# Another order of the engines' pieces in a pipelined FFN-attention-FFN kernel

## The diff under test

The pieces themselves stay as they are. Each engine's list of pieces in a round is put in another order, and the table of bank uses follows it. On DVE, `lower_parts` stands before `route`, `normalise(0)` before `keep`, and `global_probs` after the maxima of block 3. On PE, `experts(f, 3)` and `logits(c, 3)` and `(c, 4)` stand before `global_logits` and `values`, and the logits of stage b are spread otherwise. On POOL, `combine_all(f, 2)` stands before the first `rsqrt`.

```diff
--- before.py
+++ after.py
@@ -77,12 +77,12 @@
 
 
 USES = {
-    "T": "b_nt a_xt e_xt g_gate b_lg g_loc c_ot0 g_gmt a_bias e_bias c_ot1 c_ot2 c_ot3 b_pgt b_vg".split(),
-    "Y0": "b_q f_exp2 b_v0 f_exp3 a_exp0 a_exp1 a_exp2 a_exp3 e_exp0 e_exp1 c_wo0 c_wo1 c_wo2 c_wo3".split(),
-    "Y1": "b_k f_exp2 b_v1 f_exp3 c_bt0 a_exp0 a_exp1 a_exp2 a_exp3 e_exp0 e_exp1 c_bt1 c_bt2 c_bt3".split(),
-    "O": "c_o0 c_o1 c_o2 c_o3 b_mt0 b_mt1".split(),
-    "S0": "c_s0 c_s2 c_s4 b_s0 c_s6 b_s2 b_s4 b_s6".split(),
-    "S1": "c_s1 c_s3 c_s5 b_s1 c_s7 b_s3 b_s5 b_s7".split(),
+    "T": "b_nt a_xt e_xt g_gate b_lg c_ot0 g_loc g_gmt a_bias e_bias c_ot1 c_ot2 c_ot3 b_pgt b_vg".split(),
+    "Y0": "b_q f_exp2 f_exp3 b_v0 a_exp0 a_exp1 a_exp2 a_exp3 e_exp0 e_exp1 c_wo0 c_wo1 c_wo2 c_wo3".split(),
+    "Y1": "b_k f_exp2 f_exp3 b_v1 c_bt0 a_exp0 a_exp1 a_exp2 a_exp3 e_exp0 e_exp1 c_bt1 c_bt2 c_bt3".split(),
+    "O": "c_o0 c_o1 c_o2 b_mt0 c_o3 b_mt1".split(),
+    "S0": "c_s0 c_s2 c_s4 b_s0 b_s2 c_s6 b_s4 b_s6".split(),
+    "S1": "c_s1 c_s3 c_s5 b_s1 b_s3 c_s7 b_s5 b_s7".split(),
 }
 
 
@@ -518,12 +518,11 @@
 
             def body(r):
                 p, a, b, d, e, f = (s in r.stages for s in "pabdef")
+                if f:
+                    combine_all(r, "f", 2)
                 if p:
                     rsqrt(r, 0, "p")
-                if r.i == 0:
-                    second_buffers()
                 if f:
-                    combine_all(r, "f", 2)
                     combine_all(r, "f", 3)
                 if a:
                     combine(r, 0)
@@ -535,6 +534,8 @@
                     combine_all(r, "e", 1)
                 if a:
                     rsqrt(r, 1, "a")
+                if r.i == 0:
+                    second_buffers()
                 if b:
                     add_bias(r)
                 if a:
@@ -747,87 +748,85 @@
                     turn(r, 0, "a_xt", "a")
                 if b:
                     q_k(r)
-                if c:
-                    weigh(r, 0)
                 if f:
                     experts(r, 1, "f", 2)
                 if e:
                     turn(r, 2, "e_xt", "e")
                 if c:
+                    weigh(r, 0)
                     weigh(r, 1)
                 if g:
                     gate(r)
-                if b:
-                    values(r)
-                if c:
-                    logits(r, "c", 3)
-                if b:
-                    global_logits(r)
                 if f:
                     experts(r, 1, "f", 3)
                 if c:
+                    logits(r, "c", 3)
                     logits(r, "c", 4)
+                if b:
+                    global_logits(r)
+                    values(r)
+                if c:
+                    weighed_turned(r, 0)
+                    weigh(r, 2)
+                    weigh(r, 3)
                 if g:
                     locations(r)
                 if c:
-                    weigh(r, 2)
-                    weighed_turned(r, 0)
-                    weigh(r, 3)
                     logits(r, "c", 5)
+                    out_turned(r, 0)
+                if b:
+                    logits(r, "b", 0)
                 if g:
                     gates_turned(r)
                 if c:
-                    out_turned(r, 0)
+                    weigh(r, 4)
                 if a:
                     bias(r, 0, "a")
                     experts(r, 0, "a", 0)
                 if b:
-                    logits(r, "b", 0)
+                    logits(r, "b", 1)
+                    logits(r, "b", 2)
+                if c:
+                    weigh(r, 5)
+                if a:
+                    experts(r, 0, "a", 1)
                 if e:
                     bias(r, 1, "e")
                 if a:
-                    experts(r, 0, "a", 1)
-                if c:
-                    weigh(r, 4)
-                if b:
-                    logits(r, "b", 1)
-                if a:
                     experts(r, 0, "a", 2)
+                if b:
+                    logits(r, "b", 3)
                 if c:
                     logits(r, "c", 6)
-                    weigh(r, 5)
                 if a:
                     experts(r, 0, "a", 3)
-                if b:
-                    logits(r, "b", 2)
-                if c:
-                    logits(r, "c", 7)
                 if e:
                     experts(r, 1, "e", 0)
                 if c:
+                    logits(r, "c", 7)
+                if b:
+                    logits(r, "b", 4)
+                if c:
                     weighed_turned(r, 1)
                 if b:
-                    logits(r, "b", 3)
+                    maxima_turned(r, 0)
                 if e:
                     experts(r, 1, "e", 1)
-                if c:
+                if b:
+                    logits(r, "b", 5)
+                if c:
+                    weighed_turned(r, 2)
                     weigh(r, 6)
-                if b:
-                    logits(r, "b", 4)
-                if c:
                     weigh(r, 7)
-                    weighed_turned(r, 2)
+                    out_turned(r, 1)
                     project(r, 0)
-                if b:
-                    logits(r, "b", 5)
-                    maxima_turned(r, 0)
-                if c:
-                    out_turned(r, 1)
                     weighed_turned(r, 3)
+                    project(r, 1)
+                if b:
+                    logits(r, "b", 6)
+                if c:
                     out_turned(r, 2)
-                    project(r, 1)
-                if b:
-                    logits(r, "b", 6)
+                if b:
                     logits(r, "b", 7)
                 if c:
                     out_turned(r, 3)
@@ -966,35 +965,36 @@
                     evacuate(r, "T", "e_xt", xt[1][:, :], T[:, :])
                 if f:
                     scale_experts(r, 1, "f", 2)
+                if c:
+                    exp(r, 2)
                 if g:
                     gate_exp(r)
                 if c:
-                    exp(r, 2)
-                if b:
-                    values(r)
-                if c:
                     pair(r, 0)
-                    exp(r, 3)
+                if f:
+                    scale_experts(r, 1, "f", 3)
                 if r.i == 0:
                     upper_experts()
-                if f:
-                    scale_experts(r, 1, "f", 3)
-                if b:
-                    global_exp(r)
+                if c:
+                    exp(r, 3)
+                if e:
+                    upper_tokens(r, 1, "e")
+                if b:
+                    values(r)
                 if c:
                     exp(r, 4)
+                    pair(r, 1)
+                    exp(r, 5)
                 if g:
                     evacuate(r, "T", "g_gmt", gmt[:, :], T[0:ROUTES, 0:P])
-                if c:
-                    pair(r, 1)
+                if b:
+                    global_exp(r)
+                if c:
                     evacuate(r, "Y1", "c_bt0", bt[0][:, :], Y1[:, 0:P])
-                    exp(r, 5)
+                if a:
+                    scale_experts(r, 0, "a", 0)
                 if b:
                     global_tokens(r)
-                if a:
-                    scale_experts(r, 0, "a", 0)
-                if e:
-                    upper_tokens(r, 1, "e")
                 if a:
                     scale_experts(r, 0, "a", 1)
                     scale_experts(r, 0, "a", 2)
@@ -1003,11 +1003,11 @@
                 if a:
                     scale_experts(r, 0, "a", 3)
                 if c:
-                    exp(r, 7)
+                    pair(r, 2)
                 if e:
                     scale_experts(r, 1, "e", 0)
                 if c:
-                    pair(r, 2)
+                    exp(r, 7)
                 if e:
                     scale_experts(r, 1, "e", 1)
                 if c:
@@ -1277,64 +1277,64 @@
                 p, g, a, b, c, d, e, f = (s in r.stages for s in "pgabcdef")
                 if p:
                     statistics_x(r)
+                if b:
+                    lower_parts(r)
                 if f and r.halved("f"):
                     combine_half(r, "f", 2)
                 if g:
                     route(r)
-                if b:
-                    lower_parts(r)
-                if g:
                     choose(r)
                 if b:
                     global_shift(r)
+                if c:
+                    normalise(r, 0)
                 if f and r.halved("f"):
                     combine_half(r, "f", 3)
                 if a:
                     lower_tokens(r, 0, "a")
                 if g:
                     keep(r)
-                if c:
-                    normalise(r, 0)
+                if e:
+                    lower_tokens(r, 1, "e")
                 if r.i == 0:
                     lower_experts()
                 if b:
```

(115 more changed lines are left out.)

## The computation

```python
x = x + 0.5 * ffn(layernorm(x))      # 8 experts, 128x128 each, top-1 gate
x = x + attn(layernorm(x))           # 16 heads of 16 channels
x = x + 0.5 * ffn(layernorm(x))

# ffn: probs = softmax(xt @ wg); idx = argmax(probs); a token is kept if its place
#      in its expert's queue is below the capacity of 512
#      y = sum_e gate[t, e] * (xt @ W[e].T + b[e])
# attn: q, k, v = x @ w_qkv; a window of 64 keys around each query (softmax),
#       plus softmax over every 64th key; then @ w_out + b_out
```

## Baseline

| | |
|---|---|
| median of 3 runs | 427.28 us |
| the profiled execution's own time | 430.66 us |
| its span | 428.9 us |
| PE busy | 354.5 us (83%) |
| DVE busy | 326.4 us (76%) |
| ACT busy | 248.9 us (58%) |
| POOL busy | 176.2 us (41%) |
| mean granted clock of PE | 0.938 of full speed |
| chain that ended last | PE 47%, DVE 20%, ACT 19% |

### Profiler output for the unedited kernel

One profiled execution on the slowest core, in us unless ns is written; L12 is line 12 of the kernel. 1 busy time (PEld: TensorE's weight loads), 2 busy tenths in 40 slices (PEclk: granted clock), 3 DMA queues, 4 the chain that ended last, 5 costly groups with the idle time before them and its releaser, 6 DMA issues.

```text
span 428.9 us, 11659 instructions
## 1 busy us (share of the span) xinstructions
PE 354.5 (83%) x4419; PEld 241.4 (56%) x4419; DVE 326.4 (76%) x969; ACT 248.9 (58%) x600; POOL 176.2 (41%) x255
## 2 busy tenths in 40 slices
PE   0393685989798999899989998999999989799673
PEld 0222434856675576557755775576757676656420
DVE  6555679588947996999699969895889589845563
ACT  0332531765465749675976587668767786257233
POOL 4534034015210664367345825481547252213225
PEclk9996876899979999999999999999899999889979
DMA  5800393060024000610061006000520060000000
GB/s 170 180 29 0 119 226 73 20 173 28 4 82 134 4 3 6 188 50 3 5 190 50 3 6 189 27 3 3 161 57 3 5 190 26 5 2 28 0 26 26
DMA packets 26780, 26.76 MB, mean 62 GB/s; under 512 B 3940, under 2 KB 22436, under 8 KB 26724
## 3 DMA queue, kind: packets, MB, share of 16 engines
q1 hardware_dynamic: 26724, 26.01, 22.1%
HBM read 17.09 MB, written 8.91 MB: 61 GB/s over the span
## 4 chain that ended last, share of the span: by engine, by line
PE 47%; DVE 20%; ACT 19%; issue 5%; DMA 5%; POOL 1%; SPq 1%; ACTq 0%; POOLq 0%; DVEq 0%
PE bank_S L689 8%; ACT scaled L876 7%; PE bank_Y L623 5%; PE bank_T L611 4%; PE bank_Y L625 4%; PE bank_Y L624 4%; PE bank_O L708 4%; PE bank_T L579 4%; DVE rmax L1227 4%; ACT pr L891 3%; PE bank_T L650 2%; ACT xt L860 2%; ACT q L915 2%; PE bank_T L569 2%; PE bank_Y L641 2%
## 5 line engine op out<-in xcount | busy, mean ns | idle before, releaser
L876 ACT ACTIVATE scaled<-bank_Y,gms 128x128 f32<-128x128 f32 x336 | 94.2, 395 | 54.7 <-PE bank_Y L625 54.7
L689 PE MATMUL bank_S<-qx,ks 114*128 114x128 f16 (+1 forms) x1024 | 79.3, 227 | 8.5 <-DVE rmax L1227 3.8
L1227 DVE TRANSPOSE_TENSOR_REDUCE rmax<-bank_S 128x32 f32<-128x1024 f32 x64 | 79.2, 1241 | 1.6 <-PE bank_S L689 0.7
L689 PEld LDWEIGHTS bank_S<-qx,ks 114*128 114x128 f16 (+1 forms) x1024 | 67.0, 102 | 22.0 <-DVE rmax L1227 4.7
L891 ACT ACTIVATE pr<-bank_S 128x1024 f32<-128x1024 f32 x64 | 66.0, 1033 | 19.1 <-PE bank_S L689 17.9
L486 POOL TENSOR_TENSOR twos<-scaled 128x256 f32<-128x256 f32 x32 | 23.9, 746 | 84.8 <-ACT scaled L876 84.8
L472 POOL TENSOR_TENSOR rstd<-ve,mhalf 128x4 f32<-128x4 f32 x24 | 24.4, 1015 | 79.4 <-DVE ve L1056 79.4
L623 PE MATMUL bank_Y<-we_hi,xt_lo 128*128 128x512 f16 x128 | 51.7, 404 | 5.8 <-DVE odd L1156 2.1
L624 PE MATMUL bank_Y<-we_hi,xt_hi 128*128 128x512 f16 x128 | 51.5, 402 | 0.0
L625 PE MATMUL bank_Y<-we_lo,xt_hi 128*128 128x512 f16 x128 | 51.2, 400 | 0.0
L502 POOL TENSOR_TENSOR fours<-scaled 128x512 f32<-128x512 f32 x20 | 26.1, 1305 | 37.1 <-ACT scaled L876 37.1
(11 more groups left out here) (117 smaller groups left out, 715.4 us busy)
## 6 DMA issues: line engine op xcount, KB each, us to landing
ks<-k_parts SPq DMA_DIRECT2D x16, 384.0 KB, 5.2
k_parts<-k SPq DMA_DIRECT2D x8, 432.0 KB, 2.7
q_parts<-q SPq DMA_DIRECT2D x8, 384.0 KB, 2.4
qx<-q_parts SPq DMA_DIRECT2D x16, 192.0 KB
x<-in_x SPq DMA_DIRECT2D x8, 256.0 KB, 3.0
out<-y SPq DMA_DIRECT2D x8, 256.0 KB, 2.4
ks<-in_k_rows SPq DMA_DIRECT2D x2, 768.0 KB
qx<-in_q_rows SPq DMA_DIRECT2D x2, 768.0 KB
```

Of the source, the lines that this page charges most:

```text
L689: last = nc.tensor.matmul(bank[s][:, c * P:(c + 1) * P], ks[pb][0:rows, c, n % 2, (n // 2) * P:(n // 2 + 1) * P], qx[pb][0:rows, c, :, n * ...
L876: last = nc.scalar.activation(scaled[f][:, t % 2, slot, :], bank[n][:, (e - first) * P:(e - first + 1) * P], ACT.Copy, scale=gms[:, t, f, ...
L1227: nc.vector.tensor_reduce(rmax[:, n // 4, :, n % 4, :], bank[s][:, :].rearrange("p (h v q) -> p h v q", v=2, q=32), AX.X, ALU.max, apply_t ...
```

## A guess before measuring

PE was taken to bound the kernel; its waits saved in about eight rounds gave 16.6 us at most, of which about 6.5 us was taken, DVE's own savings not added. Forecast 420.8 us, range 412.0 to 430.5 us.

## Measured

Change in run time: +1.8%.

The changed kernel is slower. The ratio to the kernel before is 1.0183, with a 95% interval of 1.0131 to 1.0236: 434.7 us beside 426.9 us. Its four executions took 432.16, 437.36, 438.72 and 440.48 us, at mean granted clocks of 0.942, 0.923, 0.920 and 0.916; the ratio rests on the fast runs, here the first two. All four lie above those of the kernel before (425.87 to 427.83 us). The profiled execution is the one of 437.36 us, with a span of 435.6 us. The one profiled before took 430.66 us, with a span of 428.9 us, more than any of the timed ones.

The account below looks back on a forecast made before the run.

Parts of the forecast that it names:

- the order matters less in the rounds at the ends: Rounds at both ends of the kernel: the order of pieces was said to matter less there; no time was given.
- PE bounds the kernel: Middle rounds: PE is nearly always busy, so time is gained only where PE itself stops waiting.
- DVE's idle time can take the subtractions: DVE ahead of the gate's maxima: its idle 1.94 us takes the subtractions and kge, removing PE's 1.35 us wait.
- The wait of 0.72 us ahead of the transpose of gm_all: PE in the round shown: this wait stands behind DVE, and part of its 0.72 us should go.
- Less than half of the 2.07 us per round is kept: About eight rounds: engines leaving one wait run into the next, so about 6.5 us of at most 16.6 us is taken.
- Eight rounds bring it, 16.6 us at most: PE's two waits saved in about eight rounds: 8 x 2.07 = 16.6 us at most.
- The strongest way to a slower kernel: Bank S0, b_s2 before c_s6: stage c's exponentials wait for DVE's maxima, gates come later; 0.9 us in eight rounds, 434.5 us.

## Looking back

### Why the prediction missed

The prediction took the loss of PE's waits in a full round, multiplied it by eight rounds, kept less than half, and put the rounds that fill the pipeline at nothing. The runs split the result in two. With the new order in the rounds from 4 on alone the kernel took 417.2 us, 9.4 us less than before. The new order in the rounds before that cost 17.5 us, from 417.2 to 434.7 us (give or take 3.7 us). The step that failed is that the order matters less in the rounds at the ends.

The main cause shown in these rounds is the place of block 0 of stage b. In rounds 1 to 3 the second FFN's stage f has no batch, so PE lacks its experts to run while the parts of q and k travel to DRAM and back, and the new order puts block 0's logits, which need them, ahead of the first FFN's bias and experts. In the profiled execution PE waited 9.2 us for the stacked keys there, in three waits, against 0.6 us before; some 2.4 us of that, by an estimate, are a write of q's parts that took longer than usual in this one execution. In round 3 PE ran the work behind a 4.39 us wait at 1.2 GHz. With block 0 alone (its logits and its maximum) put back in those rounds the kernel took 428.2 us instead of 434.7 us, so this one move costs 6.5 of the 17.5 us (give or take 2.5 us), and most of what the changed kernel is slower than the kernel before (426.9 us). With the whole second half of those rounds put back it took 424.9 us, and with all of the old order there 417.2 us.

Point by point:

- *PE bounds the kernel, and DVE's idle time can take the subtractions.* This held. In full rounds the wait of 1.35 us for kge is gone, and q's subtraction, in the mean of all rounds, takes 688 ns instead of 1099 ns. With only that move made, in rounds 4 and later, the kernel took 420.7 us, 5.9 us less than before, and rounds 5 and 6 were 1.6 us shorter.
- *The wait of 0.72 us ahead of the transpose of gm_all goes in part.* It went whole in the full rounds of the changed kernel. It needed more than lower_parts: with that move alone it stayed at 0.72 us.
- *Less than half of the 2.07 us per round is kept, since engines run into the next wait.* Too low. Rounds 4, 5 and 6 became 2.5, 1.5 and 1.9 us shorter. PE's idle time fell by 1.1 us per round, a little over half of the 2.07 us, and new waits did come, as for the products that DVE combines (up to 0.7 us a round). The other 0.8 us are a term that the sum did not have: PE's busy time. It fell above all in the matmuls that weigh the values (4.51 instead of 5.07 us per round) and in the logits (8.98 instead of 9.32 us), which stand in longer runs in the new order; with `lower_parts` moved alone both stayed at 5.07 and 9.32 us.
- *Eight rounds bring it, 16.6 us at most.* Wrong. The two waits add up to 5.4 and 3.5 us in the whole kernel before, 8.9 us, in PE's waits (total, times, longest):

```profile
PE bank_T L650 <- DVE kge L1193: 5.4, 5, 1.4
...
PE bank_T L602 <- DVE ol L1244: 3.5, 5, 0.7
```

In rounds 1 to 3 before the change POOL has no sums, q's subtraction takes 0.68 to 0.69 us, and PE waits for kge only once, 0.9 us in round 1. The gain in the rounds from 4 on came out at 9.4 us, more than the 6.5 us forecast, from fewer rounds and more per round.
- *In the rounds at the ends the order matters less.* This is the step that failed, and it turned the sign: a term put at nothing measured 17.5 us. In the profiled executions the changed kernel was 18.7 us later by the end of round 3. An order tuned to a full round leans on pieces that are absent there. The prediction did not look for what PE would run ahead of block 0 without stage f's experts.
- *The strongest way to a slower kernel: the exponentials wait behind maxima in bank S0, 0.9 us in each of eight rounds, 434.5 us.* The time came out at 434.7 us, but not this way, and the near match is chance: the full rounds are shorter, and PE's waits for the gates (gm_all) sum to 3.8 us beside 3.9 us before. The nearest to it arose in round 2, where PE waited 2.20 us for block 3's maximum in bank S1, with DVE's combine in front of it.

The moved memsets are a smaller cause. The change also puts POOL's two memsets for the second buffers later in round 0. There they start together with DVE's layer norm, and one of its eight instructions took 4500 ns against a median of 334 ns. DVE's group in that stretch (minimum, median and maximum), and POOL's instructions:

```profile
L1078 DVE TENSOR_SCALAR xn<-x,mv,rstd x8: 328/334/4500, 35.9 to 41.6; 128x128 f32<-128x128 f32 x8
```

```profile
35.79 1.06 POOL L462 MEMSET va<- 128x1152 f32 x1
36.78 3.51 POOL L463 MEMSET qx<- 96x4096 f32 x1
```

PE then waited 10.5 us for the layer norm instead of 6.3 us; in the kernels that have the memsets back in their old place the wait is 6.3 us again. Of these 4.2 us the kernel before spent 1.6 us in another place: there the memsets ran beside the gate, where DVE's conversion of the chosen experts took 1.77 us, and it takes 0.18 us in the changed kernel. DVE's and POOL's instructions before the change, and then DVE's after it:

```profile
16.66 1.77 DVE L1111 CAST hotb<-hot 128x32 bf16<-128x32 f32 x1
```

```profile
14.89 3.51 POOL L463 MEMSET qx<- 96x4096 f32 x1
```

```profile
16.66 0.18 DVE L1111 CAST hotb<-hot 128x32 bf16<-128x32 f32 x1
```

Memsets and gate's maxima put back together were worth 1.8 us (428.2 to 426.4 us) on top of block 0 and 2.5 us (424.9 to 422.4 us) on top of the whole second half of the early rounds. Each is about as large as its interval, and the two moves were not run apart.

Left open: the last 5.2 us (417.2 against 422.4 us), between kernels that differ in the first half of the early rounds, and how much of the total is the lower clock. The changed kernel alone took 432.16 us at a mean clock of 0.942 and 437.36 us at 0.923, and with the old order in rounds 1 to 3 round 3 took 45.14 us at 0.92 in one execution and 43.60 us at 0.96 in another. In round 2 busy time at equal work grew by 6.1 us, in round 3 it fell by 0.7 us, since that round ran partly at 1.2 GHz before the change too (0.92).

What a wait does to the clock shows in round 3 of the changed kernel: 4.30 us without PE work, then 6.8 us at a granted clock of 0.51. The Trainium skill, page "TensorE: Matmul & The Clock Gate", section "HAM oscillation — how this bites in real kernels", says that a wait for a transfer between bursts of matmuls can bring the array back to half its clock, so that the next burst starts slow. The trace agrees.

### What to carry to other kernels

An order of pieces for a software pipeline should be judged in every kind of round, those that fill and drain it too: a piece that waits for a transfer is covered in a full round by the work of a stage that an early round lacks. Multiply a saving only by the rounds in which its wait is seen, and give the early rounds an order of their own if they need one: here the kernel with the new order in the rounds from 4 on alone took 417.2 us against 426.6 us. An idle gap on the tensor engine costs more than its length where the granted clock falls behind it. And pieces of the same kind next to each other on that engine took less busy time than pieces apart (1.08 us for 64 weighing matmuls in a row, 0.64 us for 32).

### What was not expected of the hardware

A DVE instruction with only one tensor input in SBUF (tensor_scalar in fp32, with two per-partition scalars) was held by POOL's memsets for 4500 ns, where it takes 334 ns. It did not run slower beside them but ended when the second of them did, at 40.4 us beside 40.29 us. It is no chance of one execution: two other kernels with the memsets in this place show 4499 and 4501 ns, and one with the memsets back in their old place 345 ns at most. In the kernel before, the same two memsets held a conversion (CAST, 128x32) for 1.77 us, until 18.4 us, when the second of them ended; just ahead of it a tensor_tensor with both inputs in SBUF ran beside the same memset in its usual 0.19 us. The change was meant for DVE instructions with two SBUF inputs.

The Trainium skill, page "SBUF — State Buffer", section "SBUF: two separate sides", says that the port pair that DVE and GpSimd share is locked for a whole instruction, that a DVE operation in a two-port mode contends with any GpSimd operation, and one with two SBUF inputs only with a GpSimd operation that reads SBUF. The traces agree on both: a memset reads nothing, and the tensor_tensor was not held, while the tensor_scalar and the conversion ended with the memset, as with a lock and not with shared bandwidth. That these two ran in a two-port mode is inferred and not shown by a row.
